# A recommendation tower: the last block's layers in three parts, dense features in a buffer of their own, raw tables loaded as 112 + 13 partitions

## The chip, the core and the metric

The kernel runs on one core of a Trainium2 chip. The metric is the device time of one execution in microseconds (us). Below, PE is the matrix engine (TensorE), DVE the vector engine, ACT the scalar engine, POOL the engine that issues the indirect gathers (GpSimd), SP the engine that only issues transfers. SBUF is the working memory of 128 partitions, PSUM the memory into which PE writes (here four banks of 128 x 512 and two areas psG of 128 x 8 x 128, in 32-bit floats).

## What is computed

There are 2048 samples, each with 128 dense features and 26 ids, one for each of 26 tables of rows of 128 numbers. The 27 vectors of a sample are multiplied with one another (351 dot products), and three layers follow:

```python
e = stack([tbl_f[ids[:, f]] for f in range(26)], axis=1)       # 2048 x 26 x 128
combined = concatenate([dense[:, None, :], e], axis=1)         # 27 vectors a sample
inter = einsum('bnd,bmd->bnm', combined, combined)[:, TRIU_I, TRIU_J]   # 351 pairs
h = concatenate([dense, inter, dense], axis=1)                 # 607
h = maximum(h @ W1 + b1, 0)                                    # 512
h = maximum(h @ W2 + b2, 0)                                    # 256
y = h @ W3                                                     # 1
```

## The kernel before

**Tiles and blocks.** A block (BLK) is 512 samples, four tiles of 128; there are four blocks. The first three run in a hardware loop, the last one is written out behind it with `last=True`, since there it has no following block to prepare.

**Two ways to look up rows.** Seven tables of 1000 rows (PICKED) are held in SBUF in two halves, hi (rounded by ACT) and lo (the remainder, made by DVE, `make_lo` L502), and looked up by PE: DVE compares the ids of a block with row numbers (`make_hots` L508, eight one-hot matrices a table, in a ring of three) and PE multiplies them with hi and lo (`pick` L640, L649 and L651, 16 matmuls a pick). The ids of a pick come by a broadcast transfer that ACT issues (`load_wide` L380), two picks ahead. Seven picks belong to each block: three run at its start, four for the next block between the tiles of this one; ahead of the first block PE makes four (picks 3 to 6 of block -1) and then the three of block 0. The other 19 tables are gathered by POOL: for each tile one indirect transfer a table (L368), 128 rows of 512 bytes into `rows[t]`, 19 a tile, 304 in all. POOL starts a tile when its ids are in (`idx_in`) and PE has read the tile's buffer (`rows_read`). There are four buffers, one for each tile of a block.

**The raw tables** of the start are loaded by SP (L340), 125 partitions of 8 rows each, 4 KB a partition. Three go into `dots`, four into `rows[2]` and `rows[3]`. So POOL also waits for the last lo (`lo_done`) ahead of tile 2 of the first block. ACT casts the seven one after another (L375) and issues the ids of later picks only behind these casts. DVE's order at the start is: lo of table f + 1, then the one-hots of the f-th pick.

**A tile.** PE turns the 19 gathered matrices (`turn_tile` L654, L661, four to a bank); ACT and DVE take turns in copying the banks to `emb` (`drain_tile`). In `emb` a sample has 32 places, so that neighbouring samples of one feature lie 32 elements apart. `place_dense` (L410, ACT) copies the tile's dense features, which SP loads into a spare slot of `rows[t]`, to `emb`. Then PE multiplies: four samples a matmul, 32 matmuls a tile in four groups of eight (`products` L664, L671), and ACT and DVE copy the dot products to `dots`. Three groups of a tile come ahead of the turning of the next tile, one behind it.

**The layers of a block.** After the fourth tile PE turns the dot products, 26 transposes (L724), drained by ACT and DVE to `pairs`, turns them back in 12 transposes (L739) to `feats`, and multiplies: for each of four outputs o one matmul with the dense features (`one_dense` L677, L680, which reads them out of `emb`) and three with the pairs (L754), then 16 for the second layer (L761). The dense matmuls of o = 0 and 1 stand ahead of the transposes and ahead of the transposes back. A 32-bit matmul is two records in the trace, a transpose is one. ACT and DVE apply the bias and the maximum into `h1`, which lies in the same memory as `dots`. DVE adds the second bias and makes the last sum (L568), and ACT, after waiting for it (`h2_done`), issues the transfer of y (L483).

**What sets the order.** Each engine's order is written out by hand. The four PSUM banks are handed out by the table FILLS, which says for each filling which bank it takes and who drains it; waits are on counts that are worked out from that table.

Of the kernel before, what the change touches and what calls it, by code (L numbers as in the profile page):

```python
# [24 lines left out]
P = 128  # L25
TILES = 4
# [7 lines left out]
DENSE = NG  # L34
# [5 lines left out]
RW = ROWS // RT  # L40
KEPT = 4
# [5 lines left out]
USED = 4 * NW - (NW - NF + 1)  # L47

# [23 lines left out]
def build(nc, tables, ids_g, ids_p, dense, consts, w_pairs, w_dense, b1, w2, last, y):  # L72
# [30 lines left out]
    ORDER = list(FILLS)  # L103
    assert PT == 3 and O1 == 4 and 2 * P == H2

    def left_out(i, what):

        return isinstance(i, int) and i == NB - 1 and what[0] == "pick" and what[1] >= SOON

    def before(i, what, signalled=False):  # L110


        return sum(FILLS[x][0] == FILLS[what][0] and not (signalled and x[0] == "pick")
                   and not left_out(i, x) for x in ORDER[:ORDER.index(what)])

    def in_block(bank, signalled=False):
        return sum(FILLS[x][0] == bank and not (signalled and x[0] == "pick") for x in ORDER)
# [5 lines left out]
    def pick_bank(i, pick):  # L123
        return pick - SOON if ahead(i) else FILLS["pick", pick][0]

    def out_count(i, what):


        return i * in_block(FILLS[what][0]) + before(i, what) + 2
# [7 lines left out]
    G_TURN = TILES * G_TILE  # L137
    G_BACK = G_TURN + len(TURNS)
    G_USES = G_BACK + 1
    HOTS = NPICK * RT  # L140

# [32 lines left out]
    with ExitStack() as ctx:  # L174
# [10 lines left out]
        rows = [sb(f"rows{t}", [P, DENSE + 1, P]) for t in range(TILES)]  # L185
# [3 lines left out]
        emb_q = emb[:, :, :].rearrange("d t (g q f) -> d f q t g", q=4, f=NW)  # L189
# [55 lines left out]
        dense_in = [sem(f"dense_in{t}") for t in range(TILES)]  # L245
# [15 lines left out]
        def drain(eng, name, i, what, copy, *args):  # L261

            s, by = FILLS[what]
# [4 lines left out]
        def drain_tile(eng, name, i, t, copy):  # L268
            for n, four in enumerate(FOURS):

                s = FILLS["tile", t, n][0]
# [3 lines left out]
        def drain_dots(eng, i, t, part, samples, G_out, copy):  # L275
            for n in part:
                use = t * G_TILE + n
# [10 lines left out]
        def drain_pairs(eng, i, half, G_out, copy):  # L288
            for n, banks in enumerate(TURNS):
                use = G_TURN + n  # L290
# [4 lines left out]
                for k, j in enumerate(banks[half]):  # L295
                    at = j * (j - 1) // 2
                    last = copy(pairs[:, :, at:at + j],
                                psG[s][:, 4 * half + k, :].rearrange("g (q i) -> g q i", q=4)[:, :, 0:j])
                last.then_inc(G_out[s], 1)

        def drain_feats(eng, name, i, half, G_out, copy):
            for k in range(PT - 1):

                s = FILLS["back", k][0]
                drain(eng, name, i, ("back", k), copy, feats[:, k, :], bank[s][0:PW, :])

            s = G_BACK % 2
            eng.wait_ge(G_full[s], i * on(s, G_USES) + on(s, G_USES))
            at = half * BLK // 2
# [492 lines left out]
```

## Time and profile before

| | before |
|---|---|
| median of 3 runs | 452.85 us (451.04 to 454.27) |
| span of the profiled execution | 449.1 us |
| PE busy | 389.1 us (87%) |
| DVE busy | 246.7 us (55%) |
| ACT busy | 182.5 us (41%) |
| POOL busy | 300.8 us (67%) |

The span runs from the first to the last instruction of the profiled execution; the median of the timed runs is 3.75 us more. A busy engine is not yet the one that the end waits for, so the shares say less than the chain of work that ended last, and each stretch of the span has its own limits.

### The profile page before, as it was taken

To read this page: it belongs to the slowest core of one execution; us is meant where nothing else is said; L and a number is where in the kernel's file an instruction comes from. 1 tells how busy PE (TensorE), PEld (TensorE's weight loads), DVE (VectorE), ACT (ScalarE), POOL (GpSimd) and SP (SyncE) were. 2 spreads that over 40 slices of the span, in tenths; PEclk is the share of its full clock that TensorE was granted. 3 is DMA by queue.
4 is the path that set the end of the run, shared out by engine and by line. 5 is a ranking of instruction groups with operands and counts; after the bars stand their busy time and mean duration, and the time that the engine had idled before them with its cause. 6 is when DMAs were issued, how large, how long until landed. Compare 5 with 4: busy or idle time off the path is not lost.

```text
span 449.1 us, 6704 instructions
## 1 busy us (share of the span) xinstructions
PE 389.1 (87%) x2194; PEld 294.9 (66%) x2194; DVE 246.7 (55%) x501; ACT 182.5 (41%) x322; POOL 300.8 (67%) x308
## 2 busy tenths in 40 slices
PE   6540999899999999899999998999999988809997
PEld 2420668878863778778864777888846777709635
DVE  1440897677641695676631885766613946504414
ACT  1213174635640434644622246455514257605400
POOL 5787647777777777777777777777777777770000
PEclk9585799999999999999999999999999999957999
DMA  5445834232322253232222333233222312220000
GB/s 137 165 166 182 225 84 107 59 86 74 85 54 53 52 112 88 54 99 72 64 53 53 63 107 83 63 96 75 58 51 54 75 50 53 54 51 6 1 0 0
DMA packets 21482, 34.39 MB, mean 77 GB/s; under 512 B 8720, under 2 KB 11408, under 8 KB 21466
## 3 DMA queue, kind: packets, MB, share of 16 engines
q0 software_dynamic: 9728, 19.94, 18.7%
q10 hardware_dynamic: 6220, 9.45, 7.6%
q1 hardware_dynamic: 5518, 4.79, 3.3%
q8 instruction: 9, 0.15, 0.1%
q14 instruction: 7, 0.06, 0.0%
HBM read 34.15 MB, written 0.01 MB: 76 GB/s over the span
## 4 chain that ended last, share of the span: by engine, by line
POOL 57%; issue 19%; PE 11%; DMA 5%; SPq 5%; DVE 2%; POOLq 0%; ACT 0%; DVEq 0%
POOL rows L368 57%; DMA rows<-tbl 4%; PE bank L754 2%; SPq L340 2%; SPq L334 2%; PE psG L671 2%; PE bank L761 2%; PE bank L680 2%; DVE onehot L516 1%; PE bank L649 1%; DMA ids_wide<-ids_p 1%; PE bank L661 1%; PE bank L651 1%; PE psG L724 1%; DMA rows<-tbl,idx 1%
## 5 line engine op out<-in xcount | busy, mean ns | idle before, releaser
L368 POOL DMA_INDIRECT rows<-tbl,idx x304 | 300.6, 989 | 102.4 <-issue 95.5
L649 PE MATMUL bank<-onehot,hi 125*128 125x512 f32 x224 | 97.7, 436 | 28.9 <-DVE onehot L516 23.5
L516 DVE TENSOR_SCALAR onehot<-ids_wide,const 125x512 fp32r<-125x512 int32 x224 | 103.7, 508 | 30.4 <-DMA ids_wide<-ids_p 16.8
L671 PE MATMUL psG<-emb 128*122 128x104 f32 x1024 | 113.7, 270 | 2.0 <-ACT emb L375 1.3
L671 PEld LDWEIGHTS psG<-emb 128*122 128x122 f32 x1024 | 111.4, 187 | 4.0 <-issue 3.8
L375 ACT COPY emb<-bank 128x512 f32<-128x512 f32 (+1 forms) x76 | 73.2, 1044 | 96.9 <-PE bank L651 75.1
L497 DVE COPY dots<-psG 32x208 f32<-32x208 f32 (+1 forms) x128 | 66.5, 519 | 53.5 <-PE psG L671 52.4
L651 PE MATMUL bank<-onehot,lo 125*128 125x512 f32 x224 | 91.4, 408 | 0.0
L375 ACT COPY dots<-psG 32x208 f32<-32x208 f32 x128 | 65.1, 509 | 61.2 <-PE psG L671 60.4
L649 PEld LDWEIGHTS bank<-onehot,hi 125*128 125x128 f32 x224 | 43.9, 196 | 58.7 <-issue 24.0
L661 PE MATMUL bank<-const,rows 128*128 128x128 f32 x304 | 42.2, 286 | 24.5 <-DMA rows<-tbl,idx 15.4
L661 PEld LDWEIGHTS bank<-const,rows 128*128 128x128 f32 x304 | 35.1, 146 | 31.3 <-DMA rows<-tbl,idx 16.1
L497 DVE COPY emb<-bank 128x512 f32<-128x512 f32 x32 | 31.9, 1036 | 32.9 <-PE bank L661 32.8
L651 PEld LDWEIGHTS bank<-onehot,lo 125*128 125x128 f32 x224 | 44.3, 198 | 4.3
L754 PE MATMUL bank<-feats_h,wp 117*128 117x512 f32 x96 | 43.6, 596 | 0.0
L754 PEld LDWEIGHTS bank<-feats_h,wp 117*128 117x128 f32 x96 | 18.1, 192 | 27.8 <-issue 26.7
L680 PE MATMUL bank<-emb,wd 128*128 128x512 f32 x32 | 30.1, 1028 | 0.0
L761 PE MATMUL bank<-w_sb,dots 128*128 128x256 f32 x128 | 28.3, 379 | 0.0
L761 PEld LDWEIGHTS bank<-w_sb,dots 128*128 128x128 f32 x128 | 24.3, 190 | 5.0 <-issue 1.9
L378 ACT ACTIVATE dots<-bank,b_sb 128x512 f32<-128x512 f32 x8 | 5.5, 687 | 51.0 <-PE bank L754 51.0
L493 DVE TENSOR_TENSOR feats_h<-bank,emb 128x256 f32<-128x256 f32 x16 | 9.7, 608 | 26.3 <-PE bank L761 26.3
L500 DVE TENSOR_SCALAR dots<-bank,b_sb 128x512 f32<-128x512 f32 x8 | 6.0, 751 | 32.8 <-PE bank L754 32.8
(31 smaller groups left out, 129.0 us busy)
## 6 DMA issues: line engine op xcount, KB each, us to landing
ids_wide<-ids_p ACTq DMA_DIRECT2D x28, 256.0 KB
rows<-tbl,idx POOLq DMA_INDIRECT x304, 2.6
rows<-tbl SPq DMA_DIRECT2D x4, 500.0 KB
dots<-tbl SPq DMA_DIRECT2D x3, 500.0 KB
rows<-dense SPq DMA_DIRECT2D x16, 64.0 KB, 1.9
wp<-w_pairs ACTq DMA_DIRECT2D x1, 702.0 KB
w_sb<-w ACTq DMA_DIRECT2D x1, 512.0 KB
idx<-ids_g SPq DMA_DIRECT2D x16, 9.5 KB, 1.7
```

Of the source, the lines that this page charges most:

```text
L368: pool.indirect_dma_start(rows[t][:, n, :], None, tables[GATHERED[n]], bass.IndirectOffsetOnAxis(idx[t][:, n:n + 1], 0)).then_inc(rows_in[ ...
L375: return nc.scalar.copy(out, in_)
L493: return nc.vector.tensor_tensor(out.rearrange("p (t s) -> p t s", t=2), in_.rearrange("p (t s) -> p t s", t=2), b2_row, ALU.add)
L497: return nc.vector.tensor_copy(out, in_)
L516: nc.vector.tensor_scalar(onehot[:, n % RING, :], ids_wide[0:RW, ids_buffer(i, pick), :], row_no[:, k:k + 1], None, ALU.is_equal).then_inc ...
L649: nc.tensor.matmul(out[:, :], hi[f][:, k, :], onehot[:, hot % RING, :], start=(k == 0), stop=False)
L651: nc.tensor.matmul(out[:, :], lo[f][:, k, :], onehot[:, hot % RING, :], start=False, stop=(k == RT - 1)).then_inc(hot_free, 1)
L661: last = nc.tensor.transpose(out[:, k * P:(k + 1) * P], rows[t][:, f, :], ident)
L671: last = nc.tensor.matmul(psG[s][0:USED, k, 0:4 * (NF - 1)], group[:, 0:USED], group.rearrange("d (q f) -> d q f", q=4)[:, :, 1:NF], start ...
L680: nc.tensor.matmul(out[:, :], wd[:, o * P:(o + 1) * P], emb_q[:, DENSE], start=True, stop=False)
L754: done = nc.tensor.matmul(out[:, :], wp[:, k, o * P:(o + 1) * P], feats[:, k, :], start=False, stop=(k == PT - 1))
L761: done = nc.tensor.matmul(out[:, 0:H2], h1[:, k, q * P:(q + 1) * P], w2_sb[:, k, :], start=(k == 0), stop=(k == O1 - 1))
```

## The change

**Raw tables.** Each of the seven loads becomes two, of 112 and of 13 partitions, on the same queue and the same semaphore.

**Dense features.** They are loaded for a whole block, by one transfer, into `dense_sb`, and no longer into `rows[t]`. They lie there by the place of a sample in its group of four and then by group (the host arranges them so), which is the order of the columns of `feats`. `one_dense` reads them from there. `place_dense` copies all four tiles to `emb` at the start of a block. SP loads the next block's when PE has done the block's last dense matmul (`dense_used`).

**The last block.** A second table LAST_FILLS is made for it, with parts: tiles 0 and 1, tile 2, tile 3. After the last tile of a part all its products and then all its layers run, for 256 or 128 samples, and only then is the next tile turned. The other blocks run their layers in one part as before. The counts `G_before`, `G_turn` and `G_back` follow from the parts. Y is written by one transfer a part, and the host puts its values in order.

Cut to its core (the counts and names that only follow are left out):

```diff
+RAW_SPLIT = RW // 16 * 16
+PARTS = [(0, TILES)]
+LAST_PARTS = [(0, 2), (2, 1), (3, 1)]
...
+    for part, (first, tiles) in enumerate(LAST_PARTS):
+        for t in range(first, first + tiles):
+            for what in tile_fills(t):
+                LAST_FILLS[what] = n % 4, "dve" if what[2] % 2 else "act"
+                n += 1
+        a, b, c, d = [(n + k) % 4 for k in range(4)]
+        LAST_FILLS |= part_fills(part, tiles)
...
+    def G_before(i, t):
+        return t * G_TILE + sum(len(TURNS) + 1 for first, tiles in parts(i) if first + tiles <= t)
...
-        rows = [sb(f"rows{t}", [P, DENSE + 1, P]) for t in range(TILES)]
+        rows = [sb(f"rows{t}", [P, NG, P]) for t in range(TILES)]
+        dense_sb = sb("dense_sb", [P, 4, P])
...
-            def load_dense(i, t):
-                sp.dma_start(rows[t][:, DENSE, :], dense[:, bass.ds(i * BLK + t * P, P)]
-                             ).then_inc(dense_in[t], 16)
+            def load_dense(at):
+                sp.dma_start(dense_sb[:, :, :], dense[:, bass.ds(at, BLK)]
+                             .rearrange("d (q g) -> d q g", q=4)).then_inc(dense_in, 16)
...
-                sp.dma_start(raw[f], tables[PICKED[f]].rearrange("(p k) d -> p k d", k=RT)
-                             ).then_inc(raw_in[f], 16)
+                table = tables[PICKED[f]].rearrange("(p k) d -> p k d", k=RT)
+                for a, b in ((0, RAW_SPLIT), (RAW_SPLIT, RW)):
+                    sp.dma_start(raw[f][a:b], table[a:b]).then_inc(raw_in[f], 16)
...
+                sp.wait_ge(dense_used, i + 1)
+                load_dense(i * BLK + BLK)
...
-            def place_dense(i, t):
-                act.wait_ge(dense_in[t], i * 16 + 16)
-                copy(emb_f[:, DENSE, t, :], rows[t][:, DENSE, :]).then_inc(dense_placed, 1)
+            def place_dense(i):
+                act.wait_ge(dense_in, i * 16 + 16)
+                for t in range(TILES):
+                    last = copy(emb_f[:, DENSE, t, :].rearrange("d (g q) -> d g q", q=4),
+                                dense_sb[:, :, t * GROUPS:(t + 1) * GROUPS].rearrange("d q g -> d g q"))
+                last.then_inc(dense_placed, 1)
...
             def work(i, last=False):
...
+                        if not ends(i, t):
+                            drain_tile(act, "act", i, t + 1, copy)
                     drain_dots(act, i, t, SECOND, (0, 1), G_out_act, copy)
+                    if ends(i, t):
+                        layers(i, ends(i, t)[0], last)
+                        if t < TILES - 1:
+                            drain_tile(act, "act", i, t + 1, copy)
...
-                act.wait_ge(h2_done, i * 4 + 4)
+                act.wait_ge(h2_done, i * TILES + first + tiles)
...
-                nc.tensor.matmul(out[:, :], wd[:, o * P:(o + 1) * P], emb_q[:, DENSE],
-                                 start=True, stop=False)
+                return nc.tensor.matmul(
+                    out[:, 0:tiles * P].rearrange("o (q g) -> o q g", q=4), wd[:, o * P:(o + 1) * P],
+                    dense_sb[:, :, first * GROUPS:(first + tiles) * GROUPS], start=True, stop=False)
...
                     products(i, t, SECOND)
+                    if ends(i, t):
+                        layers(i, ends(i, t)[0])
+                        if t < TILES - 1:
+                            turn_tile(i, t + 1)
```

Three places show what moves. The first is SP's queue at the start of the program (`dots<-tbl` and `rows<-tbl` are raw tables, `idx<-ids_g` the ids of the gathered tables). Before:

```order
L330 DMA idx<-ids_g 128x19
L340 DMA dots<-tbl 125x1024 x2
L334 DMA rows<-dense 128x128
L330 DMA idx<-ids_g 128x19
L340 DMA dots<-tbl 125x1024
L340 DMA rows<-tbl 125x1024
L334 DMA rows<-dense 128x128
```

The same stretch of the changed kernel:

```order
L383 DMA idx<-ids_g 128x19
L395 DMA dots<-tbl 112x1024
L395 DMA dots<-tbl 13x1024
L395 DMA dots<-tbl 112x1024
L395 DMA dots<-tbl 13x1024
L383 DMA idx<-ids_g 128x19
L395 DMA dots<-tbl 112x1024
L395 DMA dots<-tbl 13x1024
L395 DMA rows<-tbl 112x1024
L395 DMA rows<-tbl 13x1024
```

Each table has two issues instead of one, and the dense features no longer stand between them.

The second is PE in the last block, from the second tile's turning on (L661 turns a tile, L671 its products, L680 the dense features, L724 and L739 the dot products, L754 and L761 the two layers). Before:

```order
L661 MATMUL bank<-const,rows 128x128 x19
L671 MATMUL psG<-emb 122x104 x32
L661 MATMUL bank<-const,rows 128x128 x19
L671 MATMUL psG<-emb 122x104 x32
L661 MATMUL bank<-const,rows 128x128 x19
L671 MATMUL psG<-emb 122x104 x40
L680 MATMUL bank<-emb,wd 128x512
L724 MATMUL psG<-const,dots 128x122 x26
```

In the changed kernel (L737, L747, L757, L776, L792, L810 and L818 are the lines that were L661, L671, L680, L724, L739, L754 and L761), from the second tile's turning to that of the third:

```order
L737 MATMUL bank<-const,rows 128x128 x19
L747 MATMUL psG<-emb 122x104 x40
L757 MATMUL bank<-dense_sb,wd 128x256
L776 MATMUL psG<-const,dots 64x122 x26
L757 MATMUL bank<-dense_sb,wd 128x256
L792 MATMUL bank<-const,pairs 117x64 x8
L792 MATMUL psG<-const,pairs 117x64 x4
L810 MATMUL bank<-feats_h,wp 128x256 x6
...
L818 MATMUL bank<-w_sb,dots 128x256 x8
L737 MATMUL bank<-const,rows 128x128 x19
```

The layers of the first two tiles have moved ahead of the third tile's turning, with half the columns and the same number of transposes; all products of the second tile stand ahead of them.

The third is ACT between the first part and the third tile in the changed kernel (the two ACTIVATE drain the first layer, the three copies from `bank` the turned tile, those from psG the dot products):

```order
L433 ACTIVATE dots<-bank,b_sb 128x256 x2
L548 DMA y<-y_sb 128x2
L430 COPY emb<-bank 128x4x128 x2
L430 COPY emb<-bank 128x3x128
L430 COPY dots<-psG 32x8x26 x8
```

The issue of y, with its wait for DVE's last sum, now stands ahead of a tile's drains; before it was ACT's last instruction of the block.

## Rows read from the trace of the kernel before

**Rows 1.** The page: chain by engine; groups (line, busy us, mean ns, idle before)
```profile
POOL 57%; issue 19%; PE 11%; DMA 5%; SPq 5%; DVE 2%; POOLq 0%; ACT 0%; DVEq 0%
...
L368 POOL DMA_INDIRECT rows<-tbl,idx x304 | 300.6, 989 | 102.4 <-issue 95.5
...
L375 ACT COPY emb<-bank 128x512 f32<-128x512 f32 (+1 forms) x76 | 73.2, 1044 | 96.9 <-PE bank L651 75.1
```

**Rows 2.** Timeline, start of the span: start us, us, engine, line, what [idle before]
```profile
11.18 1.04 ACT L375 CAST hi<-dots 125x1024 fp32r<-125x1024 f32 x1 [7.62 <-DMA dots<-tbl]
...
39.57 1.04 ACT L375 CAST hi<-rows 125x1024 fp32r<-125x1024 f32 x1 [3.90 <-DMA rows<-tbl]
...
44.04 1.28 DVE L516 TENSOR_SCALAR onehot<-ids_wide,const 125x512 fp32r<-125x512 int32 x3 [16.00 <-DMA ids_wide<-ids_p]
...
61.58 1.11 POOL L368 DMA_INDIRECT rows<-tbl,idx  x1 [6.96 <-DVE lo L505]
...
68.86 1.99 PE L661 MATMUL bank<-const,rows 128*128 128x128 f32 x16
...
69.93 0.45 ACT L375 COPY emb<-rows 128x128 f32<-128x128 f32 x1
```

**Rows 3.** Table of windows: stretch, us, busy by engine, PE's clock, DMA share, GB/s
```profile
22.00:39.00 17.00, 5.46 (x20) 3.43 (x18) 5.92 (x10) 3.14 (x3) 13.38 (x12) 0.70 0.48 163
44.00:55.00 11.00, 10.02 (x31) 7.40 (x31) 9.00 (x18) 1.12 (x1) 8.33 (x8) 0.71 0.92 247
...
405.00:449.00 44.00, 40.91 (x201) 28.52 (x201) 16.38 (x39) 12.24 (x32) 0.00 (x0) 0.96 0.00 0
```

**Rows 4.** Timeline of PE: fourth tiles of blocks 1 and 2, tiles of block 3
```profile
211.21 1.97 PE L661 MATMUL bank<-const,rows 128*128 128x128 f32 x16
...
308.87 1.97 PE L661 MATMUL bank<-const,rows 128*128 128x128 f32 x16
...
360.87 2.02 PE L661 MATMUL bank<-const,rows 128*128 128x128 f32 x16
...
365.19 5.33 PE L671 MATMUL psG<-emb 128*122 128x104 f32 x48 [1.31 <-ACT emb L375]
...
373.52 6.97 PE L671 MATMUL psG<-emb 128*122 128x104 f32 x64
381.95 2.34 PE L661 MATMUL bank<-const,rows 128*128 128x128 f32 x19 [1.46 <-DMA rows<-tbl,idx]
```

**Rows 5.** Timeline of POOL: last gathers of blocks 1, 2 and 3
```profile
207.43 0.94 POOL L368 DMA_INDIRECT rows<-tbl,idx  x1 [0.30 <-issue]
...
306.13 1.09 POOL L368 DMA_INDIRECT rows<-tbl,idx  x1 [0.30 <-issue]
...
402.54 0.94 POOL L368 DMA_INDIRECT rows<-tbl,idx  x1 [0.30 <-issue]
```

**Rows 6.** The chain that ended last, its end: start us, us, engine, line
```profile
405.07 4.07 PE bank L661 x19
409.14 8.52 PE psG L671 x80
417.65 1.72 PE bank L680 x2
419.37 2.80 PE psG L724 x26
...
425.21 5.27 PE bank L754 x12
...
439.07 6.92 PE bank L761 x32
```

**Rows 7.** Timeline, the layers of block 3: two drains of ACT, the issue of y
```profile
417.69 1.00 ACT L375 COPY dots<-psG 32x208 f32<-32x208 f32 x2 [0.67 <-PE psG L671]
...
421.61 1.12 ACT L375 COPY pairs<-psG 128x60 f32<-128x60 f32 x7 [0.26 <-PE psG L724]
...
447.26 0.35 ACTq L483 DMA_DIRECT2D y<-y_sb  x1
```

More of the change, by code:

```diff
@@ L123, in pick_bank @@
     def pick_bank(i, pick):
-        return pick - SOON if ahead(i) else FILLS["pick", pick][0]
+        return pick - SOON if ahead(i) else fills(i)["pick", pick][0]
     def out_count(i, what):
-        return i * in_block(FILLS[what][0]) + before(i, what) + 2
+        return i * in_block(fills(i)[what][0]) + before(i, what) + 2
     G_TILE = GROUPS // 8
@@ L286, in drain_dots, with drain_pairs @@
                 last.then_inc(G_out[s], 1)
-        def drain_pairs(eng, i, half, G_out, copy):
+        def drain_pairs(eng, i, part, half, G_out, copy):
+            groups = parts(i)[part][1] * GROUPS
             for n, banks in enumerate(TURNS):
-                use = G_TURN + n
+                use = G_turn(i, part) + n
                 s = use % 2
@@ L745, in work @@
-                for o in range(O1):
-                    if o >= 2:
-                        one_dense(i, o)
-                    out = bank[FILLS["one", o][0]]
-                    for k in range(PT):
-                        if k < PT - 1:
-                            copied(i, "back", k)
-                        else:
-                            G_copied(i, G_USES)
-                        done = nc.tensor.matmul(out[:, :], wp[:, k, o * P:(o + 1) * P],
-                                                feats[:, k, :], start=False, stop=(k == PT - 1))
-                    filled(done, "one", o)
@@ L757, in work @@
-                for q in range(4):
-                    out = free_bank(i, "two", q)
-                    for k in range(O1):
-                        copied(i, "one", k)
-                        done = nc.tensor.matmul(out[:, 0:H2], h1[:, k, q * P:(q + 1) * P],
-                                                w2_sb[:, k, :], start=(k == 0), stop=(k == O1 - 1))
-                    filled(done, "two", q)
+                    if ends(i, t):
+                        layers(i, ends(i, t)[0])
+                        if t < TILES - 1:
+                            turn_tile(i, t + 1)
@@ L800 @@
     result = run_bass_kernel_spmd(nc, [arrays], core_ids=[0])
-    return np.asarray(result.results[0]["y"]).reshape(batch, 1)
+    y = np.asarray(result.results[0]["y"]).reshape(-1)
+    out, at = [], 0
+    for first, tiles in PARTS * (batch // BLK - 1) + LAST_PARTS:
+        by_chunk = y[at:at + tiles * P].reshape(4 // tiles, tiles * GROUPS, tiles)
+        out.append(by_chunk.transpose(1, 2, 0).reshape(-1))
+        at += tiles * P
+    return np.concatenate(out).reshape(batch, 1)
```

252 lines of the change are left out of this document (155 added, 97 removed).

## The prediction

> **What bounds the kernel now.** I first read the chain of work that ended last, then the groups by line [rows 1]. It runs 57% through L368, the indirect gathers that POOL issues, and not through the engine that is busiest: PE is busy 87% of the span, but has only 11% of the chain. One gather takes 0.99 us busy on average and there are 304 of them. The chain has three stretches, and the views below are read one stretch at a time.
>
> Start, 0 to 61.58 us [rows 2]. Seven raw tables arrive one behind the other: the first is rounded by ACT (the cast to hi) at 11.18, the seventh at 39.57, so (39.57 - 11.18) / 6 = 4.73 us for each 512 KB. Behind it ACT's queue issues the ids of the third pick, and DVE starts that pick's one-hots at 44.04, 4.5 us after the cast began and after 16.00 us without work, released by those ids; some picks on DVE makes the seventh lo, and released by it POOL, which had been idle for 6.96 us since 54.62, starts gathering the third tile at 61.58. So the raw tables hold up two engines: PE by its picks, POOL by the buffers that the tables lie in. The table of windows says what limits them [rows 3]: between 22 and 39 us the 16 DMA engines are busy 48% at 163 GB/s, while between 44 and 55 us they are busy 92% at 247 GB/s. There was room for more while the tables came.
>
> Middle, to 405 us. The last gathers of blocks 2 and 3 end at 307.22 and 403.48 [rows 5], 96.3 us for 76 gathers, 1.27 each. PE turns the fourth tile of blocks 1 and 2 at 211.21 and 308.87 [rows 4], 97.7 us apart. The two go at almost one pace, and the rows of block 2's fourth tile are turned 1.65 us after their last gather ended, the same as the 1.6 us at the end of block 3 (403.48 to 405.07, [rows 5, 6]). So 1.65 us is the landing, and PE is level with POOL there.
>
> End, 405.07 to 449.1 us [rows 6, 7]. PE had stood idle 13.96 us for the last rows. From then everything is in series: 4.07 turning the tile, 8.52 products, then the layers of the whole block from 417.65 to 445.99 (28.3 us), then DVE's last sum and the transfer of y, 3.1 us to the end of the span.
>
> **The change part by part.** Start: each raw load becomes one of 112 and one of 13 partitions. What they cost is not in the trace. Not worse than 4.73 us a table; at best, at 247 GB/s of which the gathers take some 50 (64 KB each 1.27 us), 3.58 MB take 18 us. The second is nearer to what rows 3 show to be possible, so I take the seventh table in by about 21 us instead of 39.6. Then the ids of the third pick land near 25.5 (4.5 us later, as from 39.57 to 44.04), the last lo is done at most 17.5 us behind that (as 44.04 to 61.58), by 43, and PE turns the first tile 24.8 us behind it (as 44.04 to 68.86), near 50. POOL reaches its third tile at 54.62 in any case, since it has 38 gathers to issue before it: its whole wait of 6.96 us goes, with 11 us to spare, and no more than that can go. PE gains 18.5 us there, more than it can use. DVE's one-hots, of which several ran while POOL stood still, now run beside gathers, and the gathers from 61.58 on took 1.11 us against 0.99 on average: I give back 0.5 and take 6.5 us (bounds 5.5 and 7.0).
>
> The Trainium skill (DMA: Bandwidth & Descriptors, section on why a DMA increments its semaphore by 16) gives a cause: a transfer is spread over the largest number up to 16 that divides its partitions, so 125 gives 5 engines, 112 gives 16 and 13 gives 13. The busy share of 48% agrees with it. By that rule seven tables would take about a third of their present 33 us, an estimate of 11 us, and the sum would be the same, since POOL can't gain more than its wait.
>
> Dense features: the four copies into emb (L412, 0.45 us each, [rows 2]) now stand together ahead of the first tile's drains, 3 x 0.45 = 1.35 us later for PE, which already waits there for ACT: 1.31 us ahead of the products at 365.19 [rows 4]. The later tiles lose a copy that PE also waited for, of which I count one, 0.45. Net +0.9 us in block 3. L680 reads dense_sb with neighbours side by side instead of emb with a stride of 32: today its two records of 512 columns take 1.72 us, 0.86 each, where L754 has 5.27 / 12 = 0.44 for records of the same 512 columns, read side by side [rows 6]. I take 0.43 each; the other bound is no gain. Of the 4 x 0.86 us a block that this saves, the first two lie over drains: after the products ACT drains until 418.69 and PE could go on near 418.85, 1.2 us instead of 1.72; after the transposes ACT ends at 422.73 [rows 7], and PE could go on 0.8 behind instead of 1.72. So 0.5 + 0.9 + 0.86 + 0.86 = 3.1 us a block.
>
> Last block: the layers of tiles 0 and 1 (256 samples) run before tile 2 is turned, those of tile 2 before tile 3 is turned. Their parts by the rows above: 1.2 for the drain, 2.8 for the 26 transposes (their moving side remains 122 columns, so nothing saved; the bound below is half), 0.8 for the pairs' drain, 1.3 for the transposes back and the copy of the features (from 419.37 + 2.80 + 1.72 = 423.89 to 425.21), wp and the last two dense matmuls at 0.43 for the two records of a matmul with half of the columns, w2 at 6.92 / 4 = 1.73 a tile. Two tiles: 12 x 0.43 + 2 x 0.43 = 6.0, and 3.46: in all 15.6. One tile: 28 records at 0.115 (8.52 / 80 = 0.107 with 104 columns, 2.34 / 19 = 0.123 with 128, the middle of the two) = 3.2, and 1.73: in all 11.0. Behind each part the next tile is turned without other work beside it, and ACT first waits for h2_done and issues y, 1.65 us behind PE's end, before its three drains of 1.04 (mean of the group in [rows 1]): 4.75 us from the end of a part to the first product (block 3's first tile took 365.19 - 360.87 = 4.3). Products of one tile are 64 records of 0.107, 6.9 us.
>
> **The sum** goes on the profiled execution, 449.1 us of span; the median of the runs is 452.85, 3.75 more, and I carry the difference over. PE in block 2 can't be earlier than the rows, so it turns the fourth tile 6.5 us earlier than 308.87, after a wait: PE's block is 97.7 - 3.1 + 0.9 = 95.5, block 2's gathers took 307.22 - 208.37 = 98.9, so it waits 3 to 4 us. That may cost clock: behind a wait of 1.46 us the 19 transposes took 2.34 [rows 4], behind the one of 13.96 they took 4.07 [rows 6], so between 0 and 1.7; I take 0.6, since part of a turn is spent waiting for drains anyway. Block 2's layers give 3.1, the dense copies take 0.9. So the products of block 3's second tile, before at 380.49, are reached 6.5 + 3.1 - 0.6 - 0.9 = 8.1 earlier, 372.4. Then 1.7 for the rest of its products, 374.1; layers of two tiles, 389.7; turn, 394.4; products, 401.3; layers, 412.3; turn, 417.1 (the last rows are there since 403.48 - 6.5 + 1.65 = 398.6); products, 424.0; layers, 435.0; DVE and y, 438.1. That is 11.0 under 449.1, and 452.85 - 11.0 = **441.9 us**.
>
> POOL has then ceased to be in the end of the chain: PE has no wait of more than some 1.5 us after block 2, and the 13.96 us of idleness are filled with 15.6 + 11.0 + two uncovered turns. That is why splitting brings little by itself: unsplit, the end would be 398.6 plus the present 44.0 less 3.1, 439.5.
>
> **The rivals.** (a) The raw loads are not faster: what limits them is the one queue or HBM, not the number of engines. For it: a load's time is known only for one shape; against it: 92% and 247 GB/s right behind. Then POOL keeps its wait, PE keeps level with it, and only dense and the split remain: 6.5 less gain, less the 0.6, 447.8. (b) The parts cost more than I add up, by handovers between PE and ACT or DVE that the long matmuls hid: 2.5 us in each of three parts gives 449.4, within 1%. For it: L739 and L754 wait for copies in every part, and a part of 128 samples has 0.1 us records to cover 0.3 us of latency. Against it: the same handovers stand in rows 6 and 7 and are in my terms. (c) Slower: the same short waits drop PE's clock to the lower of its two levels (1.2 instead of 2.4 GHz) while it runs the parts. At the lower level a transpose took 0.21 instead of 0.12, so 61 us from 374 to 435, some 48 us of it matmuls, would become 38 us more, 480. Against it: the tail of before has such waits and a granted clock of 0.96 [rows 3]. It decides from 11.0 + 4.5 = 15.5 us of loss, that is about 20 us of matmuls at the lower level. (d) Better: gathers lose nothing to DVE, half-width transposes cost half (1.4 in three parts): 441.9 - 0.5 - 4.2 = 437.2.
>
> **How the numbers follow.** Forecast 0.68, (a) 0.06, (b) 0.12, (c) 0.03, (d) 0.11. Range 437 to 448.0: from (d) to just past (a), leaving out (c), most of (b) and the tails of the rest, some 0.18. Within 1% of 452.85, about what a measurement of this kernel can tell from no change, begins at 448.3: (a) and (d) and nearly all of the forecast lie below it, (b) mostly above. Faster 0.87, same 0.09, slower 0.04.
>
> **What would show it.** Start: casts to hi under 2.5 us apart and the seventh before 25 us, POOL without a wait for lo, its third tile at 54 to 56. Dense: L680's successor at 0.43 a record of 512 columns. Middle: PE waits for rows ahead of the fourth tile of blocks 0 to 2. End: the last gather ends near 397, the fourth tile of block 3 is turned near 417 without a wait for rows, parts of 15.6, 11.0 and 11.0 us. Wrong it would be if PE still waited for the last rows, if POOL waited for rows_read, or if a part took over 14 us.

## The result, and the profile after

| | before | after |
|---|---|---|
| median | 452.65 us (451.04 to 454.27, 4 runs) | 457.13 us (455.97 to 458.67, 4 runs) |
| span of the profiled execution | 449.1 us | 455.9 us |
| PE busy | 389.1 us | 392.2 us |
| POOL busy | 300.8 us | 306.6 us |
| DVE busy | 246.7 us | 252.9 us |

The ratio is 1.0106 (95% interval 1.0072 to 1.0141): the change makes the kernel 1% slower, where 441.9 us and a gain of 2.4% were forecast. The execution of 455.9 us of span took 457.96 us itself, so some 2 us lie around a span and not the 3.75 that I carried over; the profiled execution of before was a fast one among its runs. Of the 6.8 us between the two spans the medians show 4.5. Below, the forecast span of 438.1 is compared with 455.9.

First the chain and the group of the gathers from the page, then the issues of y from the view of the DMA queues (the last number is the median time from issue to landing).

```profile
POOL 50%; PE 24%; issue 17%; DVE 3%; ACT 3%; DMA 1%; POOLq 0%; ACTq 0%; DVEq 0%
...
L423 POOL DMA_INDIRECT rows<-tbl,idx x304 | 306.4, 1008 | 95.8 <-issue 95.8
```

```profile
y<-y_sb ACTq DMA_DIRECT2D x3, 2.0 KB, 1.4
y<-y_sb ACTq DMA_DIRECT2D x2, 0.5 KB, 7.4
...
y<-y_sb ACTq DMA_DIRECT2D x1, 1.0 KB, 4.2
```

PE's share of the chain has grown from 11% to 24%, as the split has to do. POOL waits for nothing but its own issue, yet a gather takes 1.008 us on average instead of 0.989 [rows 1], 5.8 us in all. The y of a whole block (16 bytes a partition) lands in 1.4 us, that of two tiles in 4.2, that of one tile (4 bytes a partition) in 7.4. The last of these stands at the very end.

The start, answering to [rows 2], from the timeline:

```profile
7.39 1.05 ACT L430 CAST hi<-dots 125x1024 fp32r<-125x1024 f32 x1 [3.89 <-DMA dots<-tbl]
...
25.17 1.04 ACT L430 CAST hi<-rows 125x1024 fp32r<-125x1024 f32 x1 [2.18 <-DMA rows<-tbl]
...
29.52 1.28 DVE L583 TENSOR_SCALAR onehot<-ids_wide,const 125x512 fp32r<-125x512 int32 x3 [7.40 <-DMA ids_wide<-ids_p]
...
40.20 1.20 DVE L572 TENSOR_TENSOR lo<-rows,hi 125x1024 fp32r<-125x1024 f32 x1
40.34 1.98 POOL L423 DMA_INDIRECT rows<-tbl,idx  x1 [0.30 <-issue]
...
54.73 1.98 PE L737 MATMUL bank<-const,rows 128*128 128x128 f32 x16
...
58.65 0.95 POOL L423 DMA_INDIRECT rows<-tbl,idx  x1 [0.30 <-issue]
```

The tables come 2.96 us apart instead of 4.73, and between 10 and 22 us the table of windows has the DMA engines full, against 48% in [rows 3]:

```profile
10.00:22.00 12.00, 9.38 (x32) 6.46 (x31) 9.37 (x16) 4.25 (x5) 9.56 (x9) 0.86 1.05 245
22.00:39.00 17.00, 8.20 (x25) 6.10 (x26) 7.82 (x16) 5.05 (x5) 13.03 (x14) 0.70 0.83 207
```

PE is 14 us earlier at its first tile. POOL has no wait, but it comes to its third tile at 58.65, not at 54.6: the first 38 gathers took 3.7 us longer. Of the 6.96 us of wait 2.9 are gained. The gather at 40.34 shows where the rest went: it begins while a lo subtraction runs and takes 1.98.

The middle, answering to [rows 4] and [rows 5], PE and POOL at the fourth tile of block 2, and the transfer of ids just ahead of it:

```profile
304.34 0.95 POOL L423 DMA_INDIRECT rows<-tbl,idx  x1 [0.30 <-issue]
304.44 0.34 ACTq L438 DMA_DIRECT2D ids_wide<-ids_p  x1
...
308.38 3.77 PE L737 MATMUL bank<-const,rows 128*128 128x128 f32 x19 [3.30 <-DMA rows<-tbl,idx]
```

The last gather ended at 305.29, 1.9 earlier than before, and PE turned the tile 3.1 us behind it, not 1.65: only 0.5 us are left of the lead. The wait of 3.30 us that was forecast is there (9.34 and 3.24 us in blocks 0 and 1), and the turn behind it takes 3.77, at a granted clock of 0.57 between 308 and 312 us.

The last block. First its first tile, timeline of PE, then the granted clock between 363 and 372 us:

```profile
363.74 8.11 PE L747 MATMUL psG<-emb 128*122 128x104 f32 x48 [1.35 <-ACT emb L430]
```

```profile
363.00:372.00 9.00, 8.26 (x51) 8.29 (x52) 2.18 (x5) 2.44 (x6) 6.87 (x8) 0.64 0.22 56
```

The same 48 records took 5.33 in [rows 4]. A granted clock of 0.64 on average says that PE ran for most of this stretch at the lower of its two levels, 1.2 instead of 2.4 GHz.

Then the chain to the end, answering to [rows 6] (start us, us):

```profile
374.58 8.53 PE psG L747 x80
384.53 2.94 PE psG L776 x26
...
395.85 3.47 PE bank L818 x16
401.03 2.54 ACT emb L430 x3
403.81 7.06 PE psG L747 x64
412.02 2.93 PE psG L776 x26
...
420.34 1.74 PE bank L818 x8
422.83 1.08 PE bank L737 x8
423.93 1.92 DVE emb L564 x2
426.68 7.06 PE psG L747 x64
435.15 2.93 PE psG L776 x26
...
445.13 1.74 PE bank L818 x8
```

for the end of the last part the table of windows (granted clock 0.76)

```profile
440.00:447.00 7.00, 6.86 (x38) 6.25 (x37) 1.13 (x5) 0.95 (x3) 0.00 (x0) 0.76 0.00 0
```

and ACT's last issue, from the timeline, answering to [rows 7]:

```profile
448.14 0.34 ACTq L548 DMA_DIRECT2D y<-y_sb  x1
```

The products of the first two tiles end at 383.1, PE is done at 446.9, y is issued at 448.14, and the span ends at 455.9. Over the forecast that is 9.0 us at the first point (374.1 forecast), 2.9 between the first and the second (60.9 forecast, 63.8 measured), 5.9 from PE's end on (3.1 forecast, 9.0 measured): 17.8 together, all of the miss of the span.

### The profile page after: what moved, and what is told of

It reads as the page before. It is cut to its first block, busy times and chain, and to the rows that moved or that the text cites. A ratio compares the mean times of both kernels' runs of the same rounds, so it can differ in the third digit from the quotient of the medians.

```text
span 455.9 us, 7060 instructions
## 1 busy us (share of the span) xinstructions
PE 392.2 (86%) x2334; PEld 314.1 (69%) x2334; DVE 252.9 (55%) x531; ACT 189.0 (41%) x360; POOL 306.6 (67%) x308
## 4 chain that ended last, share of the span: by engine, by line
POOL 50%; PE 24%; issue 17%; DVE 3%; ACT 3%; DMA 1%; POOLq 0%; ACTq 0%; DVEq 0%
POOL rows L423 50%; PE psG L747 8%; PE bank L810 5%; PE bank L818 3%; PE psG L776 3%; ACT emb L430 2%; PE bank L737 1%; PE bank L725 1%; PE bank L757 1%; PE bank L727 1%; DMA rows<-tbl,idx 1%; PE bank L792 1%; DVE dots L564 1%; DVE onehot L583 1%; ACT dots L430 1%
## 5 line engine op out<-in xcount | busy, mean ns | idle before, releaser
L423 POOL DMA_INDIRECT rows<-tbl,idx x304 | 306.4, 1008 | 95.8 <-issue 95.8
L747 PE MATMUL psG<-emb 128*122 128x104 f32 x1024 | 116.1, 273 | 4.5 <-ACT emb L430 2.5
L747 PEld LDWEIGHTS psG<-emb 128*122 128x122 f32 x1024 | 113.8, 191 | 6.7 <-issue 6.3
L737 PE MATMUL bank<-const,rows 128*128 128x128 f32 x304 | 45.3, 301 | 27.6 <-DMA rows<-tbl,idx 15.9
L737 PEld LDWEIGHTS bank<-const,rows 128*128 128x128 f32 x304 | 38.3, 155 | 35.0 <-DMA rows<-tbl,idx 17.2
L810 PE MATMUL bank<-feats_h,wp 117*128 117x512 f32 (+2 forms) x144 | 46.3, 467 | 0.0
L810 PEld LDWEIGHTS bank<-feats_h,wp 117*128 117x128 f32 x144 | 25.0, 202 | 16.6 <-issue 15.1
L818 PE MATMUL bank<-w_sb,dots 128*128 128x256 f32 x128 | 28.6, 379 | 0.0
L818 PEld LDWEIGHTS bank<-w_sb,dots 128*128 128x128 f32 x128 | 24.1, 190 | 4.5 <-issue 1.4
L433 ACT ACTIVATE dots<-bank,b_sb 128x512 f32<-128x512 f32 (+2 forms) x12 | 6.5, 545 | 45.8 <-PE bank L810 45.8
L567 DVE TENSOR_SCALAR dots<-bank,b_sb 128x512 f32<-128x512 f32 (+2 forms) x12 | 6.9, 573 | 30.7 <-PE bank L810 30.7
L776 PE MATMUL psG<-const,dots 122*128 122x122 f32 (+2 forms) x156 | 17.8, 269 | 4.0 <-DVE dots L564 2.2
## 6 DMA issues: line engine op xcount, KB each, us to landing
rows<-tbl SPq DMA_DIRECT2D x4, 448.0 KB
dots<-tbl SPq DMA_DIRECT2D x3, 448.0 KB
```

Of the source, the lines that this page charges most:

```text
L423: pool.indirect_dma_start(rows[t][:, n, :], None, tables[GATHERED[n]], bass.IndirectOffsetOnAxis(idx[t][:, n:n + 1], 0)).then_inc(rows_in[ ...
L737: last = nc.tensor.transpose(out[:, k * P:(k + 1) * P], rows[t][:, f, :], ident)
L747: last = nc.tensor.matmul(psG[s][0:USED, k, 0:4 * (NF - 1)], group[:, 0:USED], group.rearrange("d (q f) -> d q f", q=4)[:, :, 1:NF], start ...
L776: done = nc.tensor.transpose(psG[s][0:groups, 4 * half + k, 0:USED], dots_j[0:USED, j - 1, g:g + groups], ident[0:USED, 0:USED])
L810: done = nc.tensor.matmul(out[:, 0:4 * groups], wp[:, k, o * P:(o + 1) * P], feats[:, k, 0:4 * groups], start=False, stop=(k == PT - 1))
L818: done = nc.tensor.matmul(out[:, 0:H2], h1[:, k, n * P:(n + 1) * P], w2_sb[:, k, :], start=(k == 0), stop=(k == O1 - 1))
```

## Experiments

All ratios are to runs of the kernel before on the same chip, with 95% intervals. "Changed" is the kernel after.

### Where y lands: one transfer for the block, and 4-byte writes set apart

```diff
-                act.dma_start(y[:, bass.ds(i * BLK + first * P, tiles * P)]
-                              .rearrange("o (p n) -> (o p) n", n=tiles),
-                              y_sb[:, 0:tiles]).then_inc(y_out, 16)
+                if first + tiles == TILES:
+                    act.dma_start(y[:, bass.ds(i * BLK, BLK)].rearrange("o (p n) -> (o p) n", n=TILES),
+                                  y_sb[:, :]).then_inc(y_out, 16)
...
-                        ALU.max, ALU.mult, accum_out=y_sb[:, n:n + 1]).then_inc(h2_done, 1)
+                        ALU.max, ALU.mult, accum_out=y_sb[:, first + n:first + n + 1]).then_inc(h2_done, 1)
```

> The changed kernel, but the last block's y is gathered in four columns and written by one transfer of 128 x 4 at the end, as in the other blocks; ACT still waits for DVE's last sum after each part. Theory A (the transfers of 4 bytes a partition land late, 7.4 us from issue against 1.5 us for 16 bytes a partition): the last transfer lands about 1.5 us after its issue and the time falls by 5.5 to 6.5 us, to about 451. Rival (the late landing comes from where the transfer stands, at the end of a long queue, and not from its shape): it lands after 7 us again and the time stays at 457.

450.05 us (446.19 to 451.77, 10 runs), ratio 0.9929 (0.9899 to 0.9960), 7.1 us under the changed kernel. Four of the ten lie below 448.0 and six above 449.5; the profiled execution took 446.69 us. In its timeline y is issued at 442.69, and the span ends at 444.6: 1.9 us instead of 7.8.

```profile
442.69 0.36 ACTq L549 DMA_DIRECT2D y<-y_sb  x1
```

So the transfer itself accounts for 5.9 us; the rest of the 7.1 lies within the spread of this kernel's runs. The second kernel tells size from neighbourhood. It is the changed one; only the last part's y goes to an output of its own, still 4 bytes a partition, with 64 bytes from one to the next:

```diff
+                if first == TILES - 1:
+                    act.dma_start(y_apart[:, 0:1], y_sb[:, 0:1], allow_slow_non_contiguous=True).then_inc(y_out, 16)
```

> The changed kernel, but the last part's y (4 bytes a partition) is written to an output of its own with 64 bytes between neighbours, instead of side by side. Theory A1 (the late landing comes from many small writes into one 64-byte piece of memory): it lands in about 1.5 us and the span falls by some 6 us. Theory A2 (any 4-byte write is slow, wherever it goes): it lands after 7 us again, and the span stays near 455.

The view of the DMA queues has, for the second part's y (still side by side) and for the last one's

```profile
y<-y_sb ACTq DMA_DIRECT2D x1, 0.5 KB, 6.9
y_apart<-y_sb ACTq DMA_DIRECT2D x1, 0.5 KB, 1.4
```

and a span of 445.8, from one execution. So 128 writes of 4 bytes land in 1.4 us when they lie apart and in 6.9 to 7.4 when they lie side by side. It is not the size of a write alone that costs. What it costs to lie side by side and what it costs to write into the same output as the earlier stores, this kernel does not separate; the stores of 16 bytes go into that output too and land in 1.4. (Its span is 10.1 under the changed kernel's, of which this is 6; the other 4 are PE's, which was done at 442.7.)

### The last block in one part

```diff
-LAST_PARTS = [(0, 2), (2, 1), (3, 1)]
+LAST_PARTS = [(0, 4)]
```

> The changed kernel with the last block's layers in one part, behind its fourth tile: what the dense buffer and the raw loads bring without the split. Theory (the gathers set the fourth tile's turn, as before): last rows land near 404.5, PE idles some 12 us ahead of them, the layers take 25.5 instead of 28.1 us and y lands in 1.5 us, so 449.5. If the split as it is were worth something, the time would be over 457.

446.40 us (445.81 to 446.87), ratio 0.9855 (0.9838 to 0.9872): better than expected, and 10.7 us better than with three parts. PE's row of the fourth tile shows the idleness that the split was to use:

```profile
402.58 4.32 PE L737 MATMUL bank<-const,rows 128*128 128x128 f32 x19 [14.61 <-DMA rows<-tbl,idx]
```

So three parts as they stand cost 10.7 us against one, and with y in one transfer they still lose by 3.6 in the medians (450.05 against 446.40), though the fastest of those ten runs (446.19) comes level. The traces of the one-part and of the changed kernel show why little can be won: the layers of the last block take PE 25.8 us in one part (from 416.1 to 441.9), and 16.2 + 11.2 + 13.1 = 40.5 us in three, with two turns of some 4.5 us between them, against an idle time of 14.6 ahead of the last rows.

### Dense copies tile by tile

In the changed kernel `place_dense(i, t)` copies one tile and stands ahead of each tile's drains, as before:

```diff
-                place_dense(i)
+                place_dense(i, 0)
...
+                        place_dense(i, t + 1)
                         if not ends(i, t):
                             drain_tile(act, "act", i, t + 1, copy)
```

> The changed kernel, but the dense features of a tile are copied to emb ahead of that tile's drains, one tile at a time as in the kernel before, still out of the block's own buffer. Theory B (four copies together delay the first tile's drains, PE waits 1.4 us twice, and in the last block its clock goes to the lower level behind these waits): the products of block 3's first tile run 48 records in 5.3 us instead of 8.1, and the time falls by 3 to 4 us, to about 453.5. Rival (the drop of the clock has nothing to do with these waits): only the wait goes, 1 us or less, and the products still take 8 us.

455.62 us, ratio 1.0055 (1.0033 to 1.0077): 1.5 us gained, half of what was expected. The products of block 3's first tile did take 5.34, but those of the third took 8.69 instead of 7.06, at the lower clock:

```profile
362.30 5.34 PE L747 MATMUL psG<-emb 128*122 128x104 f32 x48 [1.31 <-ACT emb L430]
...
400.05 8.69 PE L747 MATMUL psG<-emb 128*122 128x104 f32 x64 [1.19 <-ACT emb L430]
```

And the kernel with one transfer of y, which still has all four copies together, shows the two waits of 1.4 us with no drop behind them:

```profile
361.26 0.55 PE L737 MATMUL bank<-const,rows 128*128 128x128 f32 x3 [1.42 <-ACT emb L430]
363.12 5.34 PE L747 MATMUL psG<-emb 128*122 128x104 f32 x48 [1.31 <-ACT emb L430]
```

The other traces are as mixed: the same 48 records take 6.99 us in the one-part kernel, with four copies together, but also 6.99 in the kernel before with split loads (next section), which copies tile by tile. So the drop comes with either order and is absent with either; four copies together are not what it takes. Whether they make it more likely, single traces can't say. What they cost for certain is their wait. What decides where the clock drops stays open.

### The raw loads alone, both ways

The changed kernel with whole loads again:

```diff
-                for a, b in ((0, RAW_SPLIT), (RAW_SPLIT, RW)):
+                for a, b in ((0, RW),):
                     sp.dma_start(raw[f][a:b], table[a:b]).then_inc(raw_in[f], 16)
...
-                act.wait_ge(raw_in[f], 2 * 16)
+                act.wait_ge(raw_in[f], 16)
```

> The changed kernel with each raw table loaded in one transfer of 125 partitions again. Theory C (the early tables free POOL of its wait, but the seven lo subtractions and the one-hots of DVE then all stretch gathers, which gives most of the gain back): casts 4.7 us apart again, POOL waits 7 us for lo, gathers of the first two tiles end near 54.6 instead of 58.3, the third tile starts near 61.6, the end of the gathers moves by less than 1.5 us, and the time stays at 456 to 458.5. Rival (the raw split brings the 6.5 us that were forecast and something else eats it): the time rises to 462 or more.

460.15 us with a wide spread (457.04 to 463.07), ratio 1.0148 (1.0083 to 1.0213), some 3 us over the changed kernel, with intervals that overlap (1.0072 to 1.0141 there). That lies between the theory's 456 to 458.5 and the rival's 462, so the time decides for neither. POOL:

```profile
61.02 1.11 POOL L423 DMA_INDIRECT rows<-tbl,idx  x1 [3.59 <-DVE lo L572]
```

Here too gathers begun during a lo took up to 2.04, so the wait was only 3.59: whole loads or split ones, POOL loses time to lo. The other way, the kernel before with split loads and nothing else:

```diff
-                sp.dma_start(raw[f], tables[PICKED[f]].rearrange("(p k) d -> p k d", k=RT)
-                             ).then_inc(raw_in[f], 16)
+                table = tables[PICKED[f]].rearrange("(p k) d -> p k d", k=RT)
+                for a, b in ((0, RW // 16 * 16), (RW // 16 * 16, RW)):
+                    sp.dma_start(raw[f][a:b], table[a:b]).then_inc(raw_in[f], 16)
```

> The kernel before with the seven raw tables loaded as 112 + 13 partitions, nothing else. The dense features still stand between them in the queue. Theory C (POOL keeps only some 3 us of its 7, because lo subtractions stretch gathers): POOL starts its third tile near 58.5, gathers end 1 to 3 us earlier than 403.5, and the time falls by 1 to 3 us, to 450 to 451.5. Rival (PE, not the gathers, limits blocks 1 and 2, so the start is worth all of PE's gain): 446 or less. Rival (nothing is gained): 452.5.

450.07 us, ratio 0.9945 (0.9927 to 0.9963): 2.4 us, not 6.5. The third tile starts at 59.12:

```profile
59.12 0.96 POOL L369 DMA_INDIRECT rows<-tbl,idx  x1 [0.31 <-issue]
```

Since the one-part kernel is this one with the dense buffer added, the buffer is worth 450.07 - 446.40 = 3.7 us (4.1 by the two ratios, as they ran on different chips).

### Does lo stretch the gathers?

First each lo done twice, in the kernel with one part (a first form, `lo_twice`, without the wait between the two, gave no result):

```diff
                 nc.vector.tensor_tensor(lo[f][:, :, :], raw[f], hi[f][:, :, :].bitcast(F32),
+                                        ALU.subtract).then_inc(lo_first, 1)
+                dve.wait_ge(lo_first, f + 1)
+                nc.vector.tensor_tensor(lo[f][:, :, :], raw[f], hi[f][:, :, :].bitcast(F32),
                                         ALU.subtract).then_inc(lo_done, 1)
```

> The changed kernel with its last block in one part, and each of the seven lo subtractions of DVE done twice, one after the other, into the same place, which changes no value. Theory C: each extra subtraction (1.23 us) stretches the gather beside it by 0.6 to 1.0 us, so the third tile starts 4 to 7 us later than in the kernel with one part, where it starts at 58.2, and the time rises by as much, to 450 to 453. Rival (the stretched gathers come from the load of the queues by the raw tables, not from DVE): the gathers keep their times, the third tile starts near 58.2, and with PE ahead of the rows the time stays at 446 to 447.

447.70 us, ratio 0.9881 (0.9855 to 0.9907), third tile at 59.31: 1.1 us later, not 4 to 7. The timeline shows why:

```profile
31.14 1.20 DVE L573 TENSOR_TENSOR lo<-rows,hi 125x1024 fp32r<-125x1024 f32 x1
31.28 1.89 POOL L424 DMA_INDIRECT rows<-tbl,idx  x1 [0.30 <-issue]
32.38 1.22 DVE L576 TENSOR_TENSOR lo<-rows,hi 125x1024 fp32r<-125x1024 f32 x1
...
33.47 1.05 POOL L424 DMA_INDIRECT rows<-tbl,idx  x1 [0.30 <-issue]
```

A pair of subtractions stretches one gather by 0.95 and the next by 0.11. The price is not one for each subtraction, as I had it: it depends on where in the subtraction the gather begins. The first subtraction ends at 32.34 and the gather begun in it at 33.17, 0.83 later; the second ends at 33.60 and the gather begun 0.13 ahead of that at 34.52, 0.92 later. In the thirteen traces with DVE's subtractions 95 gathers begin while one runs, and 93 of them end 0.81 to 0.96 us after it, about the 0.94 that a gather takes alone; the other two begin with it, within 0.03 us. A gather that begins ahead of a subtraction is hardly touched. The kernel before has both cases:

```profile
17.10 0.94 POOL L368 DMA_INDIRECT rows<-tbl,idx  x1 [0.30 <-issue]
17.19 1.23 DVE L505 TENSOR_TENSOR lo<-dots,hi 125x1024 fp32r<-125x1024 f32 x1 [3.71 <-ACT hi L375]
...
21.83 1.22 DVE L505 TENSOR_TENSOR lo<-dots,hi 125x1024 fp32r<-125x1024 f32 x1 [0.36 <-ACT hi L375]
...
22.13 1.84 POOL L368 DMA_INDIRECT rows<-tbl,idx  x1 [0.30 <-issue]
```

The run itself had left both causes open, so the next kernel takes the subtraction away from DVE altogether and leaves the load of the queues as it is (it leaves out the remainder: its lo is a second rounded copy, so it computes other values and serves for the time only):

```diff
                 copy(hi[f][:, :, :], raw[f]).then_inc(hi_done, 1)
+                copy(lo[f][:, :, :], raw[f]).then_inc(lo_done, 1)
...
-                dve.wait_ge(hi_done, f + 1)
-                nc.vector.tensor_tensor(lo[f][:, :, :], raw[f], hi[f][:, :, :].bitcast(F32),
-                                        ALU.subtract).then_inc(lo_done, 1)
+                pass
```

> The changed kernel with its last block in one part, in which ACT makes lo by a second cast of the raw table (so lo holds other values, and the table lookups with it) and DVE makes none. Theory C (DVE's subtraction of 1.2 us holds up the gather that runs beside it): the gathers of 1.4 to 2.0 us in the first two tiles go, some 4 us in all, and the third tile starts at 54 to 55.5 instead of 58.2; as the gathers set the end, the time falls by 2.5 to 4 us from 446.4, to 442.5 to 444. Rival (those gathers are long because of something else at the start, such as the queues): they stay, and the third tile starts near 58 as before.

443.68 us, ratio 0.9800 (0.9762 to 0.9838), 2.7 us under the one-part kernel (the two intervals just touch). The third tile starts where the forecast had it:

```profile
40.61 1.15 POOL L423 DMA_INDIRECT rows<-tbl,idx  x1 [0.30 <-issue]
...
54.96 0.94 POOL L423 DMA_INDIRECT rows<-tbl,idx  x1 [0.30 <-issue]
```

No gather of the first two tiles is over 1.24 us; with DVE's subtractions there are six of 1.38 to 1.99 in the one-part kernel, each begun during one. That settles it for the long ones: it is DVE's subtraction. The gathers of 1.15 beside one-hots remain here.

### Two parts instead of three

Both kernels have one transfer of y and the dense copies tile by tile; they differ in the parts:

```diff
-LAST_PARTS = [(0, 2), (2, 1), (3, 1)]
+LAST_PARTS = [(0, 3), (3, 1)]
```

> The changed kernel with two parts in the last block, tiles 0 to 2 and tile 3, with one transfer of y of 128 x 4 and the dense features copied tile by tile. Theory D (each part pays some 7 us of handovers and 26 transposes whatever its size, and each turn behind a part is uncovered; two parts fit better than three into the idle time before the last rows): PE does the layers of three tiles in about 20 us, is ready near 408, and the end is 408 + 4.6 + 7.1 + 11 to 13 + 3.1 = 434 to 437 of span, 437 to 441 us. Rival (any split costs more than it hides, as the three parts did): 446 or more.

438.11 us, ratio 0.9666 (0.9629 to 0.9704). And with

```diff
-LAST_PARTS = [(0, 2), (2, 1), (3, 1)]
+LAST_PARTS = [(0, 2), (2, 2)]
```

> The same with parts of tiles 0 and 1 and of tiles 2 and 3. Theory D: the first part lies in PE's idle time, the third tile's products too, the fourth tile's turn is covered as before, and behind the last rows stand its turn, 9 us of products, 16 us of layers and 3 us of DVE and y: 435 to 438 of span, 438 to 442 us. Rival: 446 or more.

437.22 us, ratio 0.9654 (0.9625 to 0.9682). Both spans, 436.0 and 436.2, are as the sum of parts had them; the time of the second is 0.8 under the 438 that was expected at least. Three parts with both of these edits were not run, so what two parts are worth against three is read from kernels that differ in the copies too. Last, ACT's wait for DVE's sum behind the first part is dropped in each:

```diff
-                act.wait_ge(h2_done, i * TILES + first + tiles)
                 if first + tiles == TILES:
+                    act.wait_ge(h2_done, i * TILES + TILES)
```

> The kernel with parts of tiles 0 and 1 and of tiles 2 and 3 (one transfer of y, dense features copied tile by tile), in which ACT also no longer waits for DVE's last sum behind the first part. Theory: the third tile's products begin up to 1 us earlier, but PE then only waits longer for the fourth tile's rows, or not at all: 436 to 437.2 against 437.2. Rival (the uncovered turn is on the path in full): 435.5 or less.

> Parts of tiles 0 to 2 and of tile 3, one transfer of y, dense features copied tile by tile, and ACT no longer waiting for DVE's last sum behind the first part. Theory: here the fourth tile's turn behind the part is uncovered and on the path, as PE comes to it some 5 us after its rows; ACT's 1 us of lateness goes, 437.1 against 438.1, and it ends within 1 us of the other split in two.

436.07 us (ratio 0.9637, 0.9611 to 0.9663) with tiles 2 and 3 together, 437.08 us (0.9661, 0.9625 to 0.9697) with the last alone; about 1 us less in each, near the noise. The first is the fastest kernel of the study, 3.6% under the kernel before. In its last block PE turns the fourth tile at 402.98 without a wait for the rows, covered by products as before the change, and one set of layers of 256 samples follows:

```profile
402.98 1.91 PE L737 MATMUL bank<-const,rows 128*128 128x128 f32 x16
...
406.13 8.68 PE L747 MATMUL psG<-emb 128*122 128x104 f32 x80
414.65 0.62 PE L757 MATMUL bank<-dense_sb,wd 128*128 128x256 f32 x2
...
427.02 3.62 PE L818 MATMUL bank<-w_sb,dots 128*128 128x256 f32 x16
```

## Why the prediction was wrong, step by step

**Raw loads** (seventh table by about 21, third tile at 54.62, "I give back 0.5 and take 6.5"). The loads became faster, if less so (25.2), and POOL's wait went; rival (a) did not happen. The term was mis-sized: POOL lost 3.7 us on its first 38 gathers and another 1.0 by block 2, and "give back 0.5" had priced DVE's one-hots and not its subtractions. The lead at the end of block 2's gathers was 1.9 us, and 2.4 us is what the split of the loads is worth alone. The trace of before had the row for it: two of its first gathers took 1.84 and 1.89, each begun during a lo. That it had only two, where the changed kernel has five, is in part luck: three more of its subtractions ran beside gathers, but each of those gathers had begun 0.09 to 0.38 us ahead. The seven tables took 7 x 2.96 = 21 us, near the 18 of the sum and not the estimate of 11: between 10 and 22 us the queues moved 245 GB/s, about the 247 of [rows 3].

**Landing** ("so 1.65 us is the landing"). In block 2 it was 3.1, with the 256 KB of a broadcast of ids issued 0.85 us ahead of the end of the last gather. Two nearly equal differences were made a constant, though the row of 308.87 in [rows 4] names no wait: PE was busy until then, and 1.65 was only an upper bound there. As a landing without disturbance it was right (the page's median of 2.6 from the start of the issue is 0.95 + 1.65). In all fourteen traces, where PE waited for a block's last rows, they came 1.5 to 1.7 us after the last gather in blocks 0 and 3, where no broadcast is near, and 2.5 to 3.1 us where one had been issued 0.6 to 0.9 us ahead of its end (eight cases). That points to the broadcast; a kernel with the broadcast moved was not run. With the term above this makes PE's lead at the fourth tile of block 2 0.5 instead of 6.5 us.

**Dense buffer** (3.1 us a block, +0.9 for the copies). Two records of 512 columns now take 0.86 together, as taken; the layers of block 2 take 25.5 instead of 28.1, 2.6 gained. The copies cost 1.0 us in block 3's first tile (5.35 from the turn to the products instead of 4.32) and gave back 0.4 in the second. The buffer alone is worth 3.7 us. The mechanism was right. The Trainium skill (SBUF — State Buffer, in the section Door 1: The DMA port swizzle) has accesses within one 16-byte line at full rate and puts a penalty on each that goes to a new line; 0.86 a record with neighbours 128 bytes apart against 0.43 side by side agrees with it.

**Clock** ("between 0 and 1.7; I take 0.6"). The turn behind the wait in block 2 cost 0.9 more than before, in the range. PE also went to its lower level in the first tile of block 3 (2.8 us) and in the last layers (some 2 us, granted clock 0.76), and rival (c) was worked out only as a loss of the whole stretch and given 0.03. Small drops belonged into the sum's bounds.

**Parts** (15.6, 11.0, 11.0, turns of 4.75). Measured 16.2, 11.2, 13.1 (the last with the lower clock), and 4.5 and 4.6: the handover sums were right to 5%, apart from the clock. PE did not wait for the last rows, as forecast.

**The end** ("DVE and y, 3.1 us"). This is the step that failed outright: the transfer of y was taken over from a row of another shape, 16 bytes a partition, for one of 4. No store of 4 bytes a partition stood in the trace of before, and the term was carried over without a word on the shape. It measured 9.0 us instead of 3.1 and cost 5.9 of the 17.8. The others are the lead (4.6 for the gathers, 1.4 for the landing) and the clock (2.8 and 2.1); 1.0 is left for all the rest.

**Split or not.** The prediction had spans of 438.1 with three parts and 439.5 with one, and the traces have 455.9 and 445.0. The sum for one part was 5.5 us too low (4.0 of it in the turn of the fourth tile, at 402.58 instead of 398.6), that for three 17.8: the parts and turns were in it at their size, and what it lacked stands above. Two parts, which I had not worked out, take 437.2. The slower rival (c) was built on the clock alone; the clock took 4.9 us, and the kernel became slower by y and by the gain that POOL did not bring.

## What to carry to other kernels

Price what an edit makes smaller, too: a transfer cut into thin slices at the end of a program is paid in full, and 4-byte writes side by side landed five times later than the same writes set apart or gathered to 16 bytes. When a wait of one engine goes, ask which work of a neighbour now runs beside it, and read from the rows where they met before not only how long it took but which of the two had begun first. And choose the number of parts from the idle time that there is to fill: here 14 us held one part of 16, not two parts and two uncovered turns.

## What the runs showed of the hardware

A store of 128 x 4 bytes, each beside the next, landed 6.9 to 7.4 us after its issue, one of 128 x 8 bytes after 4.2 to 4.7, one of 128 x 16 bytes after 1.4, and 128 x 4 bytes with 64 bytes from one to the next, in an output of their own, after 1.4. In the changed kernel all of the slow ones' packets had run within some 2 us of the issue, as the views of the DMA queues show; the rest passed between the last packet and the end of the transfer in the records; what happens in it no view shows. A gather that POOL began while DVE ran a subtraction of 125 x 1024 elements (1.2 us) ended 0.81 to 0.96 us after the subtraction, and so took up to 2.1 us instead of 0.95; one that had begun ahead of it took its usual time. Rows gathered just ahead of a broadcast of 256 KB on ACT's queue came up to 3.1 us after the end of the gather's issue instead of 1.6.
